# The semantic term of three score tiles added on VectorE, with the prologue, the layer change and the V banks rearranged

### Which function is being tuned?

```python
q = hidden @ Wq
k_text, v_text = text @ Wk, text @ Wv
text_out = softmax(q_h @ k_h.T * scale) @ v_h              # per head
ip_k, ip_v = ip @ Wk_ip, ip @ Wv_ip
scores = q_h @ ip_k_h.T * scale
# layer 1 only:
text_probs = softmax(q @ k_text.T * scale)                 # over all 640 channels
sem = (text_probs @ text) @ ip.T * scale                   # 100 x 645, the same for each head
fused = scores + 0.5 * sem[:, None]
ip_out = (softmax(fused) * mask[:, None]) @ ip_v_h
out = (text_out + ip_out) @ Wout + bias + hidden
```

### What was edited?

In layer 1 the score tiles 1, 3 and 5 no longer get the two products of line 629. Instead `semq` is transposed once per batch on TensorE (three float32 transposes into `rows`), ScalarE copies it to the new `sem_t`, and VectorE adds it to the four heads of each of these tiles in `st`, in place, before the exponentials. V bank A takes three tiles and bank B two (before: four and one), and ScalarE reads bank A ahead of the exponentials of tile 3. The first step's V tiles are interleaved with its row maxima. In the prologue, x is loaded first, Wq comes in two pieces (`by_tile` on the host puts each output tile together), the second weight's loads are issued later, and VectorE makes the text's scale between the halves of the first weight's low parts. In the layer change the text units are interleaved with the weights' work, and the first context fetch is issued after the text keys. The last window's fifth output tile goes behind its V products in layer 1.

```diff
+VA = 3
+ADDED = (1, 3, 5)
+        sem_t = sb("sem_t", [P, 2, len(ADDED), S], F32)
...
# sync
+            sp.dma_start(x_first, x_d[0]).then_inc(x_in[0], 16)
             sp.dma_start(const[:], const_d).then_inc(const_in, 16)
...
-            sp.dma_start(x_first, x_d[0]).then_inc(x_in[0], 16)
# tensor
             def v_tile(n, t):
-                r, g, c = n // G, n % G, int(t == 5)
-                if t in (1, 5):
+                r, g, c = n // G, n % G, int(t > VA)
+                if t in (1, VA + 1):
...
-                if t >= 4:
+                if t in (VA, NT - 1):
                     mm.then_inc(v_full, 1)
...
             def score_tile(u, j):
+                alone = l == 0 or j in ADDED
...
-                if l:
+                if not alone:
...
+            def turn_semantic(i):
+                pe.wait_ge(semq_ok, i + 1)
+                row_ready(pe, "semT", i)
+                for n, j in enumerate(ADDED):
+                    a = ip_cols(j)[0] - IPO
+                    mm = nc.tensor.transpose(rows[:, 0, n * S:(n + 1) * S], semq[i % 2][:, a:a + P], ident[0:S, 0:S])
                 mm.then_inc(row_full, 1)
...
             def window(l, i, g):
                 if ahead and g == 3:
                     text_ip(i + 1)
+                if ahead and g == 4:
+                    turn_semantic(i + 1)
                 score_tile(u, 4)
...
# tensor, ahead of the windows of layer 0
             for t in range(1, NT):
                 v_tile(0, t)
-            first_step(0)
+                if t < NT - 1:
+                    max_scores(0, t - 1)
+            max_turn(0)
# tensor, layer change
+            kt_unit(1, 0)
             weight_turn(1, 2)
-            kt_unit(1, 0), kt_unit(1, 1), kt_unit(1, 2)
+            kt_unit(1, 1), kt_unit(1, 2), kt_unit(1, 3)
+            turn(qs, q_chain, 6, "q", 1)
+            kt_unit(1, 4), vt_unit(1, 0), vt_unit(1, 1)
             weight_turn(1, 3)
-            kt_unit(1, 3), kt_unit(1, 4)
-            turn(qs, q_chain, 6, "q", 1)
-            for t in range(TT):
-                vt_unit(1, t)
+            vt_unit(1, 2), vt_unit(1, 3), vt_unit(1, 4)
...
-            for t in range(1, NT):
-                v_tile(STEPS, t)
+            v_tile(STEPS, 1)
             semantic(0)
-            first_step(1)
+            v_tile(STEPS, 2)
+            turn_semantic(0)
+            for h in range(HG - 1):
+                v_tile(STEPS, 3 + h)
+                max_scores(STEPS, h)
+            max_scores(STEPS, HG - 1)
+            max_turn(STEPS)
# scalar
             def exps(u, j):
-                act.wait_ge(s_full, u * NT + (j + 1))
+                if u >= STEPS and j in ADDED:
+                    act.wait_ge(s_sum, sums(u) + ADDED.index(j) + 1)
+                else:
+                    act.wait_ge(s_full, u * NT + (j + 1))
...
+            def turn_semantic(i):
+                row_filled(act, "semT", i)
...
+                nc.scalar.activation(sem_t[:, i % 2].rearrange("p n q -> p (n q)"), rows[:, 0, 0:len(ADDED) * S],
+                                     ACT.Copy).then_inc(row_free, 1)
             def window(l, i, g):
+                if more:
+                    v_unit(n, 0)
                 exps(u, 3)
                 if u % STEPS:
                     o_turn(u - 1)
-                if more:
-                    v_unit(n, 0)
...
+            act.dma_start(wq[:, 0], wq_d[0][:, 0]).then_inc(wq_first, 16)
+            act.dma_start(wq[:, 1:], wq_d[0][:, 1:]).then_inc(wq_in, 16)
+            load_weight(0, 0)
+            q_tile(0, 0, 0), q_tile(0, 0, 1)
+            load_weight(0, 1)
# vector
+            def add_semantic(u, j):
+                if u < STEPS or j not in ADDED:
+                    return
+                i = u // G - B
+                dve.wait_ge(s_full, u * NT + j + 1)
+                if u % G == 0:
+                    row_done(dve, "semT", i)
+                tile = st[:, j % 2, 0:Q4].rearrange("p (h q) -> p h q", h=HG)
+                term = sem_t[:, i % 2, ADDED.index(j)].unsqueeze(1).to_broadcast([P, HG, S])
+                nc.vector.tensor_tensor(tile, tile, term, ALU.add).then_inc(s_sum, 1)
             def window(l, i, g):
+                add_semantic(u, 1)
                 prob_low(u, 0)
...
+                add_semantic(u, 2)
+                add_semantic(u, 3) if 2 not in ADDED else None
                 prob_low(u, 2)
...
+                add_semantic(u, 4)
+                add_semantic(u, 5)
                 low()
                 prob_low(u, 4)
                 if more:
                     v_unit(n, 1)
...
                     maxima(n, 0)
...
-            weight_scale(0, 0)
             dve.wait_ge(t_parts, KT)
             nc.vector.tensor_reduce(ts[:, 0:1], cparts[:], AX.X, ALU.max).then_inc(t_chain, 1)
-            weight_lows(0, 0, range(4))
+            weight_scale(0, 0)
+            weight_lows(0, 0, (0, 1))
             turned_max(ts, "text")
             scale_chain(ts, t_chain, 0, ts[:, 4:5], ts[:, 5:6])
+            weight_lows(0, 0, (2, 3))
```

More of the change, by code:

```diff
@@ L93, in xattn_pair_kernel @@
         slots += [halves[n // 2][:, n % 2 * QW:(n % 2 + 1) * QW] for n in range(4)]
-        wq = cbuf[:, 0, 0:2 * CT * C].bitcast(F32).rearrange("p (k n) -> p k n", k=CT)
+        wq = cbuf[:, 0, 0:2 * CT * C].bitcast(F32).rearrange("p (c k n) -> p c k n", c=CT, k=CT)
         x_late = cbuf[:, 0, 2 * CT * C:2 * CT * (C + MT)].bitcast(F32).rearrange("p (c t) -> p c t", c=CT)
         x_first = extra[:, :].rearrange("p (c t) -> p c t", c=CT)
-        wo = (raw[:, 0:CT * C].rearrange("p (k n) -> p k n", k=CT), wq)
+        wo = (raw[:, 0:CT * C].rearrange("p (c k n) -> p c k n", c=CT, k=CT), wq)
         x_raw = raw[:, CT * C:CT * (C + MT)].rearrange("p (c t) -> p c t", c=CT)
@@ L170, in xattn_pair_kernel @@
         const_in, ready, sel_in = sem("const_in"), sem("ready"), sem("sel_in")
-        x_in, wq_in, wo_in = (sem("x_in0"), sem("x_in1")), sem("wq_in"), sem("wo_in")
+        x_in, wq_first, wq_in, wo_in = (sem("x_in0"), sem("x_in1")), sem("wq_first"), sem("wq_in"), sem("wo_in")
         text_in, t_parts, t_chain, t_high, t_scaled = (sem("text_in"), sem("t_parts"), sem("t_chain"), sem("t_high"),
@@ L196, in xattn_pair_kernel @@
         sem_chain, unit_ok = sem("sem_chain"), sem("unit_ok")
+        sem_turned, s_sum = sem("sem_turned"), sem("s_sum")
         s_full, p_high, p_low = sem("s_full"), sem("p_high"), (sem("p_low_dve"), sem("p_low_pool"))
@@ L220, in on_pool, with sums @@
             return j in POOL_LOW
+        def sums(u):
+            return len(ADDED) * (u - STEPS)
         def low_done(eng, u, j):
@@ L262, in xattn_pair_kernel @@
             row_names += [("w", l, 0)] + ([] if l else [("text",)]) + [("w", l, 1), ("w", l, 2)]
-            row_names += [("w", l, 3), ("q", l)] if l else [("ctx", 0), ("q", l), ("w", l, 3)]
-            row_names += [(n, 0) for n in ("logit", "pT", "ti", "semq")] if l else []
+            row_names += [("q", l), ("w", l, 3)] if l else [("ctx", 0), ("q", l), ("w", l, 3)]
+            row_names += [(n, 0) for n in ("logit", "pT", "ti", "semq", "semT")] if l else []
             row_names += [("max", l * STEPS, h) for h in range(HG)] + [("shift", l * STEPS)]
@@ L273, in xattn_pair_kernel @@
                     row_names += [("ti", i + 1)] if ahead and g == 3 else []
+                    row_names += [("semT", i + 1)] if ahead and g == 4 else []
                     if u + 1 < (l + 1) * STEPS:
@@ L467, in linear @@
                 for k in range(CT):
-                    mm = nc.tensor.matmul(bank[:, 0:MT], weight[:, k, c * P:(c + 1) * P], src[:, k],
+                    mm = nc.tensor.matmul(bank[:, 0:MT], weight[:, c, k], src[:, k],
                                           start=(k == 0), stop=(k == CT - 1))
@@ L472, in q_tile @@
             def q_tile(l, half, c):
+                if l == 0:
+                    pe.wait_ge(wq_in if c else wq_first, 16)
+                elif c == 0:
+                    pe.wait_ge(wq_in, 32)
                 if c == 0:
-                    pe.wait_ge(wq_in, 16 * (l + 1))
                     if l:
@@ L583, in v_tile @@
                         pe.wait_ge(v_low, 2 * (n - 1) + c + 1)
-                at = (t - 1) % 4 * P
+                at = (t - 1 - c * VA) * P
                 a = ODD + (t - 1) * P
                 mm = pairs(banks[c][:, at:at + P], ips(r, a, a + P), ip_weights(1, g * P, (g + 1) * P))
-                if t >= 4:
+                if t in (VA, NT - 1):
                     mm.then_inc(v_full, 1)
@@ L619, in score_tile @@
                 a, b = ip_cols(j)
+                alone = l == 0 or j in ADDED
                 for h in range(HG):
                     mm = nc.tensor.matmul(st[:, j % 2, h * S:(h + 1) * S], kp[:, u % 2, h, a:b],
-                                          qp[:, r % 2, q_col(g, h):q_col(g, h) + S], start=not l or h == 0,
-                                          stop=not l)
-                if l:
```

(136 more changed lines are left out.)

### Where does the old version spend its time?

The page is one execution under the profiler, slowest core; times in us unless marked ns, Lnnn a source line. Parts: engine busy times, 40 slices in busy tenths (PEclk is TensorE's granted clock), DMA queues, the critical chain, the costliest instruction groups (busy, mean ns, idle before and its releaser), DMA issues.

```text
span 1983.8 us, 54230 instructions
## 1 busy us (share of the span) xinstructions
PE 1868.7 (94%) x23379; PEld 1487.5 (75%) x23379; DVE 1122.0 (57%) x2784; ACT 777.1 (39%) x1561; POOL 436.0 (22%) x522
## 2 busy tenths in 40 slices
PE   6988999999999999998889899999999999999998
PEld 3657788788778788874566688878787878888874
DVE  4775676767676767546631445455555555454542
ACT  3233454455454545442221333434343433343441
POOL 2132332433242424221000111111111112121210
PEclk9998999999999999999989899999999999999999
DMA  6651343343333343343363122323231413232211
GB/s 257 132 173 45 127 139 116 123 125 117 108 119 108 111 139 96 128 152 122 114 100 83 25 53 77 92 67 98 54 100 40 122 48 104 58 105 53 87 44 42
DMA packets 122167, 198.51 MB, mean 100 GB/s; under 512 B 40408, under 2 KB 109416, under 8 KB 115336
## 3 DMA queue, kind: packets, MB, share of 16 engines
q1 hardware_dynamic: 116600, 164.50, 29.7%
q10 hardware_dynamic: 5328, 30.54, 4.1%
HBM read 133.91 MB, written 60.88 MB: 98 GB/s over the span
## 4 chain that ended last, share of the span: by engine, by line
PE 77%; DVE 9%; ACT 5%; POOL 3%; DMA 3%; issue 3%; ACTq 0%; SPq 0%; POOLq 0%; DVEq 0%
PE proj L498 50%; PE pv L645 5%; PE proj L468 5%; PE st L629 4%; PE rows L599 4%; PE st L621 3%; PE rows L498 3%; ACT arena L977 2%; DMA cbuf<-w_dram 2%; PE rows L600 2%; POOL cbuf L1188 1%; DVE w_hl L1321 1%; POOL arena L1212 1%; DVE arena L1475 1%; ACT arena L960 1%
## 5 line engine op out<-in xcount | busy, mean ns | idle before, releaser
L498 PE MATMUL proj<-cbuf,w_hl 128*128 128x322 f16 (+1 forms) x3840 | 593.6, 301 | 18.3 <-DVE arena L1475 12.0
L498 PE MATMUL proj<-w_hl,cbuf 128*128 128x128 f16 x9600 | 603.4, 220 | 0.7 <-issue 0.7
L498 PEld LDWEIGHTS proj<-w_hl,cbuf 128*128 128x128 f16 x9600 | 552.9, 98 | 11.5 <-issue 1.1
L498 PEld LDWEIGHTS proj<-cbuf,w_hl 128*128 128x128 f16 x3840 | 370.0, 97 | 194.3 <-DVE arena L1475 17.7
L1212 POOL TENSOR_TENSOR arena<-arena 128x400 f16<-128x400 f32 x240 | 235.1, 980 | 969.9 <-ACT arena L977 969.9
L976 ACT ACTIVATE arena<-st,rs 128x400 f16<-128x400 f32 x480 | 286.8, 598 | 412.3 <-PE st L629 277.0
L977 ACT ACTIVATE arena<-st,rs 128x400 f32<-128x400 f32 x480 | 285.4, 595 | 0.0
L1510 DVE TENSOR_TENSOR arena<-arena 128x400 f16<-128x400 f32 x240 | 156.2, 651 | 224.8 <-ACT arena L977 219.4
L953 ACT ACTIVATE arena<-proj 128x323 f16<-128x323 f32 (+1 forms) x160 | 70.4, 442 | 528.0 <-PE proj L498 514.3
L645 PEld LDWEIGHTS pv<-arena 128*128 128x128 f16 x4480 | 184.5, 96 | 54.1 <-POOL arena L1212 17.8
L645 PE MATMUL pv<-arena 128*128 128x66 f16 (+1 forms) x4480 | 198.9, 185 | 16.6 <-POOL arena L1212 12.7
(11 more groups left out here) (163 smaller groups left out, 1810.3 us busy)
## 6 DMA issues: line engine op xcount, KB each, us to landing
arena<-k_dram SPq DMA_DIRECT2D x240, 185.2 KB, 3.6
k_dram<-arena SPq DMA_DIRECT2D x80, 322.5 KB, 3.0
c_dram<-cbuf SPq DMA_DIRECT2D x16, 1290.0 KB, 7.5
raw<-ctx_dram SPq DMA_DIRECT2D x14, 1290.0 KB, 7.8
cbuf<-c_dram SPq DMA_DIRECT2D x12, 1290.0 KB
cbuf<-w_dram ACTq DMA_DIRECT2D x24, 640.0 KB, 6.3
arena<-q_dram SPq DMA_DIRECT2D x48, 125.0 KB, 2.6
cbuf<-c_dram ACTq DMA_DIRECT2D x2, 2580.0 KB
```

The lines of the kernel that those rows point to most:

```text
L498: mm = nc.tensor.matmul(out, x[a](k), w[b](k), start=(k == 0 and m == 0), stop=(k == KT - 1 and m == 2))
```

### How fast was the old version?

| | |
|---|---|
| time, median of 3 (lowest, highest) | 1979.4 us (1978.82, 1980.15) |
| the profiled execution's own time | 1985.57 us |
| its span | 1983.8 us |
| mean granted TensorE clock | 0.988 |
| TensorE matmuls busy | 1868.7 us, 94% |
| VectorE busy | 1122.0 us, 57% |
| ScalarE busy | 777.1 us, 39% |
| GpSimd busy | 436.0 us, 22% |
| TensorE's share of the chain that ended last | 77% |

### What did the forecast say?

The prediction took TensorE to bound layer 1's steady windows (755.25 us busy of 770). From 1979.4 us it took 26 (layer 1), 8 (layer 0), 5 (prologue) and 8 (layer change), giving 1932 us, range 1914 to 1951.

### Faster or slower?

Run time went down by 2.6%.

The changed kernel takes 1929.3 us (median; 1927.5 to 1934.07) against 1979.78 us for the kernel before, a ratio of 0.9738 (95% interval 0.9715 to 0.976): 50 us less. The two profiled executions differ by 55.5 us of span, because the one of before was some 6 us above its median.

The account below looks back on a forecast made before the run.

Parts of the forecast that it names:

- layer 1's windows: Layer 1's 40 windows: 40.8 us of products leave, stalls and transposes come in, and about 26 us are kept.
- product time: Layer 1's windows: three of six pairs dropped in each of 40 windows, 120 x 0.34 = 40.8 us off the path.
- the slack at that place: Right ahead of layer 1's first row maximum: the slack is about a quarter of a microsecond.
- Cost of the additions: Layer 1's windows: 10 us of new stall, plus some 5 us of TensorE time for the transposes.
- 10 us of stall: Layer 1's windows: additions, tile 4's delayed low part and bank B's larger read stall 0.25 us per window.
- the transposes: Layer 1, on TensorE: 8 x 3 transposes cost some 5 us.
- Layer 0: Layer 0: earlier release of bank A removes most of the K projection's 12.0 us wait; 8 us gained after giving some back.
- a later exponential of tile 3: Layer 0: it gives back some of what bank A's earlier release saves, leaving 8 us.
- Prologue: Prologue: half of 5.94 us of low parts leaves the text scale's path, the interleaved first step saves more: 5 us.
- Layer change: Layer change: interleaving and reordering give about 8 us, less the later context fetch.
- the idle time that the forecast wanted to close: Layer change: TensorE is busy for only 11.34 of the 20 us from 1090 to 1110.
- the later context fetch: Layer change: an unsized deduction from the about 8 us that interleaving and reordering give.

### Why the prediction came near, and which of its terms were off

**The cause of the 50 us.** There are two of about equal size, and a smaller rest.

- In layer 1, 120 pairs of semantic products left a TensorE that was busy for 98% of the time. With them back and the additions gone the kernel took 1952.2 us, with neither 1919.3 us on the same chip: the products cost 32.9 us. What replaced them costs 10 us in layer 1's windows of the traces (812.8 to 823.0 us), 13 us by the ratios of whole kernels. Net, with the products put back and nothing else undone, the kernel was 0.0098 of the time before slower, 19 us (21.1 us in the traces' windows).
- ScalarE reads V bank A before the exponentials of score tile 3 rather than behind them. With this order alone undone the kernel is 0.0092 of the time before slower, 18 us; with the banks' old sizes (four tiles and one) as well, 0.0132 or 26 us. With the sizes alone undone it lost nothing (1924.5 us, ratio 0.9713 against 0.9738).
- The prologue gave 5.0 us and the layer change 9.1 us in the traces; neither was undone as a whole.

These don't add up as they stand, since 10.3 us in layer 1 need both the products' leaving and the V edits (the order and the sizes). Counted once each, by the traces: 13.6 us for the semantic change on the old V order (layer 1's windows, 846.9 to 833.3 us), 10.3 us that the V edits add there (833.3 to 823.0), 19.5 us in layer 0, 5.0 in the prologue, 9.1 in the layer change, less 2.0 at the end. That is 55.5 us, the difference of the two traces; the medians differ by 50, as the traced execution of the kernel before was some 6 us above its median.

**The time (1932 us forecast, 1929.3 measured) and the direction held.** The total is nearer than its terms, and that is luck: layer 0 gave 11.5 us more than forecast in the traces, and within layer 1's windows (26 us forecast, 23.9 measured) the products gave 9.5 us less in the traces and what replaced them cost 4.8 less. Without the V edits, which the forecast counted in layer 0 alone, these windows would have gained 13.6 us.

**Layer 1's windows: product time, 40.8 us forecast, 32.9 measured.** The step multiplied the pair's 0.34 us on the chain by 120. In an ordinary window three pairs went (1.02 us) and the window became 0.82 us shorter, since the second row-maximum product then waited for VectorE's first maximum (it held 0.39 us of the chain instead of 0.23). The prediction itself put the slack at that place at about a quarter of a microsecond, and so it was: with the products back that product starts 0.25 us after VectorE has finished. The 0.34 us of tile 5's pair, just ahead of it, is more than this, so not all of it could be saved. What is taken off a full engine is worth its length only until the next wait on that path.

**Cost of the additions: 15 us forecast, 10 to 13 measured; the sum was near, the reason wasn't.** The prediction put 10 us of stall on each window's first row maximum, 0.25 us in 40 windows, blaming the addition of tile 5 and bank B's larger read. A stall of 0.16 us does sit there, but it is as long in the kernel without any addition. Bank B's larger read is in it: with bank B of one tile again the product holds 0.26 us and windows are 0.13 us shorter. The additions themselves, 582 ns each on a VectorE that is 60% busy, cost an ordinary window nothing (18.70 and 18.71 us with and without). Their price, 1.3 us a batch, is in the two windows that prepare the next batch: TensorE's waits where ScalarE's fixed order makes a buffer free later (two rows of 2.5 us in all), and the transposes, 0.45 us a batch on the chain or 3.6 us, where 5 us were forecast.

**Layer 0: 8 us forecast, 19.5 measured.** The mechanism was right, the size wrong. The prediction read 12.0 us of waits for bank A off the table of waits and took a part of it, because a later exponential of tile 3 would give some back. Undoing the V edits gave all of the 19.5 us back. Two things had been missed. Behind each such wait six products that otherwise add 0.83 us to the chain added 1.00: they aren't slower (0.99 and 1.00 us in the timeline), but without a wait the first 0.17 us lie over the records ahead of them, and 38 times 0.17 us are 6.5 us that no row of waits holds. And TensorE's waits for GpSimd's low parts got shorter. The clean comparison is between the two kernels with banks of four and one, with the late and with the early read: layer 0 took 785.7 us against 764.9, 20.8 less; the waits for bank A were 12.1 us, those for GpSimd fell from 11.3 to 8.7, and with the 6.5 that makes 21.2. The Trainium skill, page "Perfetto Trace Analysis", section "Identifying the Most-Contended Engine", says that busy time of matmuls is a bad measure of how close a kernel is to the limit, since they are pipelined. This trace agrees: those 6.5 us stand in it as busy time.

**What the prediction left out: the V order in layer 1.** Before, no wait for bank A showed there, and with the products back none shows either; ordinary windows take 19.54 to 19.55 us in both. With the products gone and the V edits undone TensorE waited for bank A 31 times there, 14.6 us in all, and ordinary windows take 19.27 us; with the V edits they take 18.71. So the semantic change alone, on the old order, would have saved 0.28 us a window; the reordering is what lets the other 0.56 through. The two parts have to be counted together.

**Prologue: 5 us forecast, 5.0 measured, but not in the way forecast.** The size rests on single traces: in the seven traces with the new prologue it took 162.1 to 165.4 us, against 167.9 in the one of before. The text's scale did come 2.7 us earlier (39.26 against 41.97 us, where GpSimd's scaling begins). It was lost at once. Chain of the changed kernel:

```profile
35.20 3.01 DVE arena L1366 x2
...
39.26 8.67 POOL raw L1214 x4
47.93 6.75 POOL t_hl L1220 x4
...
55.09 9.00 PE proj L510 x48
```

GpSimd's four scalings took 8.67 us where they had taken 6.19. Two of them now run beside VectorE's last two low parts of the weight and took 2.51 and 2.52 us, and the other two, beside VectorE's low parts of the text, 1.87 and 1.88; before, two took 1.28 and two, beside low parts of the text, 1.88 and 1.87. VectorE's last two low parts of the weight took 4.02 us, where the first two took 3.01. The Trainium skill, page "SBUF — State Buffer", section "SBUF: two separate sides", says that a VectorE operation with two SBUF inputs and a GpSimd operation that reads SBUF exclude each other on a shared port pair for a whole instruction; these durations agree. Then the 48 products of the first text key took 9.00 us where they had taken 6.44 before, since the clock had fallen. Busy time and clock of the changed kernel:

```profile
48.00:55.00 7.00, 1.17 (x4) 0.38 (x2) 7.00 (x6) 1.61 (x3) 6.66 (x4) 0.89 0.86 306
55.00:64.20 9.20, 9.11 (x51) 6.03 (x52) 4.26 (x9) 0.51 (x2) 0.00 (x0) 0.71 0.85 338
```

With x loaded first and Wq in two pieces TensorE finished its query tiles sooner (its first long wait was 6.7 us, for Wq, instead of 14.7 us, for x), so it was idle for 5.9 us ahead of the text (1.0 us before), and at a granted mean of 0.71 the stretch behind ran partly at the lower level, 1.2 GHz. What did save time is the interleaving of the first V tiles with the row maxima. Before, from the first V tile to the transpose of shifts:

```profile
153.76 6.88 PE proj L498 x120
...
161.41 0.75 DVE mx L1490
...
167.92 0.52 PE rows L608 x4
```

14.2 us before (153.76 to 167.92), 8.3 us after (154.61 to 162.91). TensorE's idle time in this stretch went from 4.9 to 0.2 us, and its granted clock from 0.85 to 1.00. Up to this stretch the new prologue had gained nothing: it was 0.9 us later.

**Layer change: 8 us forecast, 9.1 measured.** Only part of it is the idle time that the forecast wanted to close: TensorE's idle time went from 25.5 to 21.2 us, and its busy time, for about the same number of products (907 and 910), from 129.7 to 124.8 us, at a granted clock of 0.92 before and 0.96 after. The interleaving wasn't undone alone, so which piece of it did this is open. The price that the forecast set against the later context fetch doesn't exist: with the fetch early again the kernel took 1929.5 us, the same.

**The end: not forecast, 2 us longer,** at the same granted clock of 0.87. The last window's fifth output tile now stands behind the V products; that this is the cause is not shown, as it was not tried alone. The clock matters as much there: with neither products nor additions the end took 27.3 us, at 1.00.

### What carries over to other kernels?

A wait of a few tenths of a microsecond that recurs in every window costs more than the table of waits shows, so compare the distance from start to start across it with a window that has no wait: here 12 us of waits hid 6.5 us more. When work is taken off the bounding engine, find the next wait on its path and free that in the same step, above all a buffer that an in-order engine reads late: moving one read ahead of one pair of exponentials was worth as much as moving 120 pairs of products. Change sizes and order one at a time, each with the other both ways: of two V edits the order gained 18 us or more, while the sizes gained 8 us with the late read and nothing with the early one.

### What did the runs show of the hardware that was not expected?

- A wait costs TensorE more than the idle time that the trace shows. Products that follow others without a wait start 0.15 to 0.17 us before the records ahead of them end; behind a wait this overlap is gone (six projection products added 1.00 us to the chain instead of 0.83). A shorter wait leaves no idle time at all: the row-maximum product added 0.39 us to the chain instead of 0.23, with a record of 0.39 and 0.38 us.
- VectorE adds a broadcast SBUF operand in place to a 128x400 float32 PSUM tile in 582 ns, and in ordinary windows this hid completely.
- GpSimd's four scalings in SBUF grew from 6.19 to 8.67 us when more of VectorE's two-input operations ran beside them (one of 1.28 us took 2.51), and those grew too (3.01 to 4.02 us for two).
